# A rotated pixels-to-modes loop: forward h, transposes, forward w, with the first transposes ahead of it

**Profiler page.** One profiled execution on the slowest core, in us unless ns is written; L12 is line 12 of the kernel. 1 busy time (PEld: TensorE's weight loads), 2 busy tenths in 40 slices (PEclk: granted clock), 3 DMA queues, 4 the chain that ended last, 5 costly groups with the idle time before them and its releaser, 6 DMA issues.

```text
span 2288.9 us, 181560 instructions
## 1 busy us (share of the span) xinstructions
PE 1902.5 (83%) x84742; PEld 1488.4 (65%) x84742; DVE 1023.1 (45%) x1454; ACT 982.4 (43%) x1837; POOL 211.7 (9%) x177
## 2 busy tenths in 40 slices
PE   6799999997999999969998999899976663667685
PEld 5577778996777789957777999677753331222232
DVE  3343334553343345533333454344320002999858
ACT  2344443442444434424444444344457773322232
POOL 0011100000111000001110000011110000343200
PEclk8799999997999999989999999899999997799897
DMA  5344454553777745537777454377764440000000
GB/s 122 83 158 154 155 211 163 218 202 86 283 285 287 302 166 217 202 97 286 289 289 298 184 206 179 114 292 291 286 267 165 165 165 15 0 0 0 0 1 18
DMA packets 96878, 395.01 MB, mean 173 GB/s; under 512 B 34147, under 2 KB 50852, under 8 KB 50980
## 3 DMA queue, kind: packets, MB, share of 16 engines
q1 hardware_dynamic: 78372, 259.65, 33.2%
q10 hardware_dynamic: 18432, 134.23, 14.3%
HBM read 255.43 MB, written 138.41 MB: 172 GB/s over the span
## 4 chain that ended last, share of the span: by engine, by line
PE 67%; DVE 16%; issue 12%; ACT 3%; SPq 1%; POOL 0%; DMA 0%; DVEq 0%; ACTq 0%; POOLq 0%
PE ps_p L120 31%; PE ps_q L120 20%; PE ps_q L482 5%; PE ps_q L332 5%; DVE z_buf L925 4%; DVE z_buf L364 4%; PE ps_p L482 4%; DVE px_buf L922 2%; SPq L701 1%; ACT px_buf L649 1%; DVE px_buf L986 1%; ACT g_b L649 1%; PE ps_p L799 1%; DVE px_buf L976 1%; PE ps_p L837 0%
## 5 line engine op out<-in xcount | busy, mean ns | idle before, releaser
L364 DVE COPY z_buf<-ps_q 128x512 f32<-128x512 f32 x384 | 248.0, 688 | 554.1 <-PE ps_q L120 554.1
L120 PE MATMUL ps_q<-tabs,yt 40*32 40x64 f32 x32768 | 356.9, 228 | 40.1 <-issue 21.0
L433 ACT ACTIVATE px_buf<-ps_p 128x512 f32<-128x512 f32 x512 | 264.3, 603 | 288.1 <-PE ps_p L120 288.1
L120 PEld LDWEIGHTS ps_q<-tabs,yt 40*32 40x32 f32 x32768 | 336.9, 106 | 56.9 <-issue 55.2
L120 PEld LDWEIGHTS ps_p<-tabs,z_buf 64*64 64x64 f32 x16384 | 271.4, 136 | 145.3 <-issue 145.3
L120 PE MATMUL ps_p<-tabs,z_buf 64*64 64x64 f32 x16384 | 302.9, 222 | 21.0 <-PE ps_p L120 20.9
L321 POOL COPY t_in<-modes 128x400 f32 (+1 forms) x132 | 121.9, 923 | 1555.9 <-PE ps_q L332 816.0
L364 ACT COPY z_buf<-ps_q 128x512 f32<-128x512 f32 x128 | 75.0, 586 | 193.0 <-PE ps_q L120 193.0
L120 PE MATMUL ps_p<-tabs,px_buf 64*64 64x40 f32 (+1 forms) x8928 | 147.6, 231 | 4.3 <-issue 4.3
L120 PE MATMUL ps_p<-z_buf,conv_w 32*32 32x512 f32 (+1 forms) x4096 | 150.2, 613 | 0.0
L120 PEld LDWEIGHTS ps_p<-tabs,px_buf 64*64 64x64 f32 (+1 forms) x8928 | 141.9, 141 | 6.2 <-issue 6.2
(11 more groups left out here) (196 smaller groups left out, 2174.9 us busy)
## 6 DMA issues: line engine op xcount, KB each, us to landing
px_buf<-xt_scratch SPq DMA_DIRECT2D x134, 1024.0 KB, 4.8
xt_scratch<-px_buf ACTq DMA_DIRECT2D x128, 1024.0 KB, 4.2
z_buf<-xt_scratch SPq DMA_DIRECT2D x96, 1024.0 KB, 4.8
w_raw<-in_sw SPq DMA_DIRECT2D x16, 400.0 KB, 8.1
px_buf<-in_x SPq DMA_DIRECT2D x4, 768.0 KB, 8.5
z_buf<-xr_scratch SPq DMA_DIRECT2D x128, 24.0 KB
xr_scratch<-z_buf SPq DMA_DIRECT2D x2, 768.0 KB, 7.8
xr_scratch<-g_b SPq DMA_DIRECT2D x2, 768.0 KB, 8.7
```

The source lines that it names most:

```text
L120: return pe.matmul(*a, skip_group_check=True, **k)
L364: return copy(z_px.rearrange("p (w o) -> p w o", o=CH)[:, :, c:c + 8], SLOT[half][e].rearrange("p (w o) -> p w o", o=8))
L433: nc.scalar.activation(xt_new[p][:, 512 * bank:512 * bank + 512], P_BANK[bank], ACT.Gelu).then_inc(s["x_ready"], 1)
```

**Starting point.**

- median of 3 runs: 2293.93 us (2293.74 to 2295.22)
- profiled execution, its own time: 2291.11 us
- its span in the trace: 2288.9 us
- TensorE busy (PE): 1902.5 us, 83%
- weight loads (PEld): 1488.4 us, 65%
- VectorE (DVE) / ScalarE (ACT) / GpSimd (POOL) busy: 1023.1 / 982.4 / 211.7 us
- mean granted TensorE clock: 0.944
- chain that ended last: PE 67%, DVE 16%, issue 12%, ACT 3%

**Task.**

```python
# x: 64 images of 64x64 pixels with 3 values; width 32 channels
x = x @ fc0_w + fc0_b
for sw, cw, cb in four layers:
    x_ft = rfft2(x)                                    # pixels to modes
    out  = einsum('bixy,ioxy->boxy', x_ft[:, :, :20, :20], sw)   # mode mixing
    x1   = irfft2(out padded with zeros)               # modes to pixels
    x    = gelu(x1 + einsum('bchw,oc->bohw', x, cw) + cb)
h = gelu(x @ fc1_w + fc1_b) @ fc2_w + fc2_b            # 64 x 64 x 64
h = layernorm(h + state_space_block(h))                # scan over tokens
h = layernorm(h + routed_feed_forward(h))
```

**Change tried.** The loop body is rotated. The transposes of quad 0 are done ahead of the loop, and round q, now of 0 to 15, does forward h of quad q, transposes of quad q+1 and then forward w of quad q. The order of the steps on every engine is the same as before but for the forward w ahead of the first forward h and the forward h behind the last forward w, which are gone. The unused transposes after the last quad stay. The step numbers keep their meaning: the count for the forward w that is gone is made up by an increment of 2 on the last transposes of quad 0, and each layer counts 133 steps in place of 136.

```diff
-        TURNS, BACK_STEPS, X0, E0 = PAIRS + 1, 8 * (QUADS + 1), 4, 8
+        TURNS, BACK_STEPS, X0, E0 = PAIRS + 1, 8 * QUADS + 5, 4, 8
...
-                last.then_inc(s["pe_e"], 1)
+                last.then_inc(s["pe_e"], 2 if first(q) and n == 3 else 1)
...
-            with pe.Fori(0, QUADS + 1) as q:
-                pe_turn(pe, l, q, 0)
-                pe_turn(pe, l, q, 1)
-                pe_forward_w(pe, l, q)
+            pe_turn(pe, l, 0, 0)
+            pe_turn(pe, l, 0, 1)
+            with pe.Fori(0, QUADS) as q:
                 pe_forward_h(pe, l, q)
+                pe_turn(pe, l, q + 1, 0)
+                pe_turn(pe, l, q + 1, 1)
+                pe_forward_w(pe, l, q + 1)
+
+        def back_first_out(eng, copy, done, l, e):
+
+            for n in range(4):
+                turn_out(eng, copy, l, 0, n, e).then_inc(done, 1)
+            eng.wait_ge(s["pe_e"], pe_step(l, 0, 4))
+            copy(marks[:, 2 + e:3 + e], layer_b[:, 0:1]).then_inc(done, 1)
 
         def back_out(eng, copy, done, l, q, e):
 
-            for n in range(4):
-                turn_out(eng, copy, l, q, n, e).then_inc(done, 1)
-            if first(q):
-                eng.wait_ge(s["pe_e"], pe_step(l, q, 4))
-                copy(marks[:, 2 + e:3 + e], layer_b[:, 0:1]).then_inc(done, 1)
-            else:
-                forward_w_out(eng, copy, l, q, e).then_inc(done, 1)
             for n in range(5, 8):
                 forward_h_out(eng, copy, l, q, n, e).then_inc(done, 1)
+            for n in range(4):
+                turn_out(eng, copy, l, q + 1, n, e).then_inc(done, 1)
+            forward_w_out(eng, copy, l, q + 1, e).then_inc(done, 1)
...
-            with dve.Fori(1, QUADS + 1) as q:
+            back_first_out(dve, nc.vector.tensor_copy, s["e_dve"], l, 0)
+            with dve.Fori(0, QUADS) as q:
                 back_out(dve, nc.vector.tensor_copy, s["e_dve"], l, q, 0)
...
-                sp.wait_ge(s["pe_e"], pe_step(LAST - 1, QUADS, 7))
+                sp.wait_ge(s["pe_e"], pe_step(LAST - 1, QUADS, 3))
```

More of the change, by code:

```diff
@@ L542, in pe_back @@
             pe.wait_ge(s["x_ready"], X0 + 128 * (l + 1))
-            with pe.Fori(0, QUADS + 1) as q:
-                pe_turn(pe, l, q, 0)
-                pe_turn(pe, l, q, 1)
-                pe_forward_w(pe, l, q)
+            pe_turn(pe, l, 0, 0)
+            pe_turn(pe, l, 0, 1)
+            with pe.Fori(0, QUADS) as q:
                 pe_forward_h(pe, l, q)
-        def back_out(eng, copy, done, l, q, e):
-            for n in range(4):
-                turn_out(eng, copy, l, q, n, e).then_inc(done, 1)
-            if first(q):
-                eng.wait_ge(s["pe_e"], pe_step(l, q, 4))
-                copy(marks[:, 2 + e:3 + e], layer_b[:, 0:1]).then_inc(done, 1)
-            else:
-                forward_w_out(eng, copy, l, q, e).then_inc(done, 1)
+                pe_turn(pe, l, q + 1, 0)
[6 more added lines that the diff above has]
+            copy(marks[:, 2 + e:3 + e], layer_b[:, 0:1]).then_inc(done, 1)
+        def back_out(eng, copy, done, l, q, e):
             for n in range(5, 8):
                 forward_h_out(eng, copy, l, q, n, e).then_inc(done, 1)
+            for n in range(4):
+                turn_out(eng, copy, l, q + 1, n, e).then_inc(done, 1)
+            forward_w_out(eng, copy, l, q + 1, e).then_inc(done, 1)
         def dve_back(dve, l):
-            back_out(dve, nc.vector.tensor_copy, s["e_dve"], l, 0, 0)
-            with dve.Fori(1, QUADS + 1) as q:
+            back_first_out(dve, nc.vector.tensor_copy, s["e_dve"], l, 0)
+            with dve.Fori(0, QUADS) as q:
                 back_out(dve, nc.vector.tensor_copy, s["e_dve"], l, q, 0)
         def act_back(act, l):
-            back_out(act, nc.scalar.copy, s["e_act"], l, 0, 1)
-            with act.Fori(1, QUADS + 1) as q:
+            back_first_out(act, nc.scalar.copy, s["e_act"], l, 1)
+            with act.Fori(0, QUADS) as q:
                 back_out(act, nc.scalar.copy, s["e_act"], l, q, 1)
```

**After the run.** New time over old: 0.9905, so faster.

The changed kernel takes 2272.5 us (median of 4 runs, 2270.32 to 2273.15) against 2294.57 us before: ratio 0.9905, 95% interval 0.9888 to 0.9923, so 18 to 26 us less. In a second comparison it took 2269.93 us against 2294.45 us, ratio 0.9900 (0.9872 to 0.9927). The profiled execution took 2272.88 us.

What follows compares the result with a forecast made beforehand. TensorE was taken as the limit inside the quad loop. Savings of 3.5 + 2 + about 0.5 give 6.0 us a layer, 18 us over three layers: 2293.9 - 18 = 2276 us, range 2267 to 2284 us.

Steps and rivals of the forecast that it cites:

- The steady rounds: Middle rounds of the quad loop: TensorE's steady order is left alone, so they should cost the same.
- The way to end slower: Moved loop boundary: half a microsecond in each of 48 rounds, or new 4 us start gaps; about 2300 us; slower: 0.03.
- The end of the stage: End of the quad loop: without the unused forward h the mixing starts near 515.5 us, 3.5 us sooner a layer.
- The start of the stage: Start of the quad loop: dropping the unused forward w leaves 1.7 to 2.5 us a layer, summed as 2.
- useful work done while code is loaded: New first round: useful transposes and forward w under the same fetching may give 1 to 3 us; summed as about 0.5.
- the 4 us gap in the first round: First forward h of a layer: the 4.14 us "issue" gap is instruction fetch and should stay or move later.

**Why the prediction was right.**

**The main cause.** The kernel got 22 to 24.5 us faster because each of three layers no longer executes a forward w at the start of the quad loop and a forward h at its end, whose results nobody used, and both stood on TensorE's chain. The traces show it in place: 3.5 us a layer at the end of the loop and 1.4 to 3.7 us at its start. With the forward w alone put back the kernel took 2283.7 us and with the forward h alone 2287.4 us, against 2294.9 us for the kernel before; with both it took 2303.3 us, against 2269.9 us without them and 2294.5 us before. The rival is that the rotated order or the moved loop boundary pays by itself. A kernel in the old order that drops only the forward h took 2283.5 us, the rotated one that keeps the forward w 2283.7 us; they execute the same steps and load the same amount of code (69 packets on the instruction queue). And with the same 84742 matmul records as before, the rotated kernel is 8.8 us slower, not faster. Each step that was put back came with written-out code, so these runs show the direction and not the price of a step alone.

**The steady rounds cost the same, as forecast.** From the third on, a round takes 10.16 us before in two layers and 10.21 us in the third, and 10.20 to 10.25 us after. The short "issue" gap of the loop boundary only moved, from ahead of the transposes to ahead of the forward h (0.23 us in the loop's second round). The way to end slower that the prediction named, half a microsecond more in each of 48 rounds, did not appear.

**The end of the stage: forecast 3.5 us a layer, measured 3.5 us.** The forecast read the end of the loop as the copy of the last forward w, 0.1 us for the semaphore, and then the mixing. The forward h takes 4.1 us of matmuls, but without it the mixing has to wait for that copy, which it had covered. The trace before already held the answer: that copy ended at 515.44 us and the mixing started at 519.04 us. After the change the mixing starts 0.91 us behind the last forward w in all three layers, in place of 4.4 us.

**The start of the stage: forecast about 2.5 us a layer, measured 1.4 to 3.7 us.** The forecast took the forward w's 2.75 us of matmuls with or without the 0.68 us wait within it, and gave 0.9 us back for a wait that the forward w had covered (the trace after has 0.87 us there). That is 1.85 to 2.5 us, where the prediction wrote 1.7 to 2.5 and went on with 2. It then added 0.5 us for useful work done while code is loaded, though its text allowed 1 to 3 us; no run shows this term by itself. The three layers gave 1.8, 3.7 and 1.4 us, 6.9 us in place of 7.5 us; a second trace of the changed kernel gave 2.4, 3.6 and 2.9 us, 8.9 us. The term was sound on average and poor for single layers: it sits on top of gaps that vary from layer to layer and execution to execution. In the first round they add up to 3.5 to 4.8 us a layer before, and to 3.5 to 5.5 us in the two traces after.

**What the sum lacked.** The gap ahead of the first transposes shrank from 2.2 to 1.87 us in each layer, 1.0 us in all. It is 1.87 us in every kernel whose first transposes stand ahead of the loop, and 2.2 us in both that have them inside it, the kernel before and the one in the old order without the forward h. The rest of the distance lies, as far as the traces show, in the base: the profiled execution of the kernel before took 2291.1 us, 3.5 us below its median, and single runs of that kernel spread over 2286 to 2304 us. The traced executions differ by 18.2 and 21.4 us, the medians by 22 and 24.5 us, and the forecast was 18. That it meets the first of these to 0.2 us is luck: a second execution moved the start of the stage by 2 us.

**The slow first round stays, and it is the loading of code.** The prediction took the 4 us gap in the first round for instruction fetch, from its place alone. Writing out one more round ahead of the loop, with no step added, made the kernel 11 to 14 us slower, with a second gap of 2 to 3 us behind the first and 11 more packets of 16 KB on the instruction queue. So each round that runs on new code pays again. The traces also hold the packets themselves. In layer 0, in the gap before, from 344.03 to 348.17 us, one packet ran from 345.94 to 346.89 us; in the gap after, from 341.13 to 346.61 us, one ran from 344.16 to 345.11 us. The eight kept traces have 30 gaps of 2 us or more in the first rounds, and in each such a packet runs within the gap or as it starts, though not every packet brings a gap. The queue's line in the DMA view of these two gaps, before and after:

```profile
q8 instruction: 1, 0.02, 1.4%
q8 instruction: 1, 0.02, 1.1%
```

And the gaps stand one block of code apart. In the first round before, 65 matmul records follow the gap of 0.68 us up to the end of the forward w and 62 more lead to the gap of 4.14 us. Then 34 and 94 lead to one of 0.36 us. With a weight load for each that is 254 and 256 records.

```profile
342.91 1.12 PE L120 MATMUL ps_q<-tabs,px_buf 64*64 64x40 f32 x62
...
349.05 2.77 PE L120 MATMUL ps_p<-tabs,px_buf 64*64 64x40 f32 x94
352.18 2.14 PE L120 MATMUL ps_p<-tabs,px_buf 64*64 64x40 f32 x66 [0.36 <-issue]
```

What sets the length of a gap was not tried: a packet takes about 1 us, and the pixel loads run at the same time. The Trainium skill says, in "Runtime: NRT & Kernel Launch", section "Instruction fetch mechanics", that instructions are fetched in 16 KiB blocks of 256 over the sequencer's own DMA queue. The packets here agree (64 packets, 1.05 MB). The same section of the Trainium skill calls the cost of crossing a block mostly hidden; here, on the first pass over the code, it is not, with idle gaps of 4.14 and 5.49 us.

**What to carry to other kernels.**

A software-pipelined loop that runs one round too many executes dead work at both ends; it is worth the length of those steps less whatever they covered, and the wait that comes free behind them (here 0.9 us, a copy out of PSUM) can be read from the trace before. Rotate the loop so that the dead ends drop out with as little written-out code as possible: the 32 transposes ahead of this loop cost one more packet of code in the whole run, a written-out round in each of three layers cost 11 to 14 us. Before moving code out of a loop, count its instructions as a price. The rotated loop here still does 32 unused transposes after the last quad, which take 3.65 us in a steady round; dropping them was not tried.

**What the hardware showed that was not expected.**

- The number of 16 KB packets on the instruction queue follows TensorE's records (matmuls and weight loads) in newly written-out code, 256 to a packet. The transposes ahead of the loop are 64 records in each of three layers, 0.75 packets: 64 became 65. Put back, the forward w is 320 records a layer, 3.75 packets: 69 against 65. The forward h is 512, 6 packets: 71. The written-out round is 896, 10.5 packets: 76. A float32 matmul counts twice here, since 80 matmuls of the forward w leave 160 matmul and 160 weight load records; a float32 transpose counts once, 32 leave 32 and 32. I had expected about 450 instructions and two packets for that round; it was 896 records and 3.5 packets.
- A packet of new code cost 1.0 to 1.2 us in the kernel with the round written out (11 to 14 us over 11 packets). In the kernel with both steps put back it was 0.8 us (8.8 us over 11 packets more than before), if the rotated order by itself costs nothing. Both are estimates from medians.
- Behind the gaps the granted clock stood at half for some us, so a gap costs more than its length. Behind the 4.14 us before and behind 3.94 and 2.84 us with the round written out, 16 transposes took 3.67 us in place of 1.96. What the gap would cost without the clock's fall was not tried.
